# A decoder layer: two maxima over the 128 partitions move from GpSimd's library instruction to TensorE and VectorE

## The diff under test

A vector of 128 per-partition maxima is spread on the diagonal of a 128x128 tile (`ident32` times the vector, on VectorE). TensorE multiplies a matrix of ones with it, in fp32, so that every partition of the result holds all 128 values in its row; VectorE takes the row maximum from PSUM. GpSimd's two `partition_all_reduce` calls are gone. In TensorE's order the product for `gx` stands before the turning of the batch's second tile, and the one for `gu` before the first scores of the first attention. `ffn_scales` on VectorE moves from after the first attention to before it.

```diff
 # GpSimd
-            def reduce_gu():
-                pool.wait_ge(gu_ready, 1)
-                g.partition_all_reduce(gu_all[:], gu_max[:], P, bass.bass_isa.ReduceOp.max).then_inc(gu_all_ready, 1)
             def attention_inputs(b):
                 if is_first(b):
                     round_x(b, 0)
-                pool.wait_ge(gx_ready, b + 1)
-                apart(pool, pool_passed)
-                g.partition_all_reduce(gx_all[:], gx[:], P, bass.bass_isa.ReduceOp.max).then_inc(gx_all_ready, 1)
                 round_x(b, 1)
...
             attention_inputs(0)
-            reduce_gu()
             attention(0)
 # TensorE
+            def share_max(ready, count, done):
+                pe.wait_ge(ready, count)
+                te.matmul(turn_bank[:, 1, 0:P], ones[:], spread[:], start=True, stop=True).then_inc(done, 1)
             def attention_inputs(b):
...
                     last.then_inc(qkv_done, 1)
+                share_max(gx_ready, b + 1, gx_all_ready)
                 for step in range(NT + 2):
                     if step + 1 < NT:
                         turn_x(b, step + 1)
...
+                if is_first(b):
+                    pe.wait_ge(qT_copied, NT)
+                    share_max(gu_ready, 1, gu_all_ready)
 # VectorE
-                v.tensor_reduce(gu_max[:], gu[:], AX.X, ALU.max, apply_absolute_value=True).then_inc(gu_ready, 1)
-                dve.wait_ge(gu_ready, 1)
+                in_setup(v.tensor_reduce(gu_max[:], gu[:], AX.X, ALU.max, apply_absolute_value=True))
+                v.tensor_scalar(spread[:], ident32[:], gu_max[:], None, ALU.mult).then_inc(gu_ready, 1)
             def ffn_scales():
                 dve.wait_ge(gu_all_ready, 1)
+                in_setup(v.tensor_reduce(gu_all[:], turn_bank[:, 1, 0:P], AX.X, ALU.max))
...
             def attention_inputs(b):
                 scale_x(b, slice(1, NT))
-                v.tensor_reduce(gx[:], xm[:], AX.X, ALU.max).then_inc(gx_ready, 1)
+                chain.done(v.tensor_reduce(gx[:], xm[:], AX.X, ALU.max))
+                if is_first(b):
+                    dve.wait_ge(constants, 1)
+                v.tensor_scalar(spread[:], ident32[:], gx[:], None, ALU.mult).then_inc(gx_ready, 1)
...
                 dve.wait_ge(gx_all_ready, b + 1)
+                chain.done(v.tensor_reduce(gx_all[:], turn_bank[:, 1, 0:P], AX.X, ALU.max))
                 chain.done(v.reciprocal(gx_inv[:], gx_all[:]))
...
             attention_inputs(0)
+            ffn_scales()
             attention(0)
-            ffn_scales()
```

More of the change, by code:

```diff
@@ L98, in decoder_layer @@
         gx_inv = sb("gx_inv", [P, 1])
+        spread = sb("spread", [P, P])
         fw = sb("fw", [P, 3, NT])
```

## The computation

```python
def act_quant(x):
    scale = 127.0 / clip(max(abs(x), axis=-1, keepdims=True), 1e-5)
    return clip(round(x * scale), -128, 127) / scale

def bit_linear(x, W):                       # ternary weights with one scale
    s = clip(mean(abs(W)), 1e-5)
    return x @ (clip(round(W / s), -1, 1) * s).T

# attention, 16 heads of 32
xq = act_quant(x)
q, k, v = (act_quant(heads(bit_linear(xq, W))) for W in (Wq, Wk, Wv))
w = act_quant(softmax(q @ k.T / sqrt(32)))
y = act_quant(act_quant(w @ v) joined @ ternary(Wp).T)
x = layernorm(x + y)
x = layernorm(x + wkv(w_decay, u, k=x, v=ctx))
# feed-forward, 1408 hidden
h = silu((x @ gate_w.T) * gate_s) * ((x @ up_w.T) * up_s)
x = layernorm(x + (h @ down_w.T) * down_s)
```

## Baseline

| what | before |
|---|---|
| time, median of 3 runs | 1034.38 us (1033.9 to 1037.24) |
| span of the profiled execution | 1035.0 us |
| TensorE matmul busy | 647.6 us (63%) |
| VectorE busy | 740.0 us (71%) |
| ScalarE busy | 560.7 us (54%) |
| GpSimd busy | 539.8 us (52%) |
| chain that ended last, by engine | DVE 26%, issue 26%, PE 25%, POOL 13%, ACT 8% |

### One profiled run, no edit

The page is one execution under the profiler, slowest core; times in us unless marked ns, Lnnn a source line. Parts: engine busy times, 40 slices in busy tenths (PEclk is TensorE's granted clock), DMA queues, the critical chain, the costliest instruction groups (busy, mean ns, idle before and its releaser), DMA issues.

```text
span 1035.0 us, 18358 instructions
## 1 busy us (share of the span) xinstructions
PE 647.6 (63%) x5416; PEld 358.9 (35%) x5416; DVE 740.0 (71%) x1451; ACT 560.7 (54%) x1179; POOL 539.8 (52%) x793
## 2 busy tenths in 40 slices
PE   1336777204776777844576776855477777845887
PEld 0113454102334444412233444423133445423333
DVE  6376987796558897696576887598485987698124
ACT  3166886423578776513378876532368876441330
POOL 5243766463457565644255665465156766474231
PEclk9675987656898889976798877976798977976898
DMA  8800000101000000102000000102000000000001
GB/s 231 190 1 1 2 2 0 41 0 41 1 1 2 2 1 1 41 10 75 1 1 1 2 2 1 39 3 72 10 1 1 3 1 1 1 0 21 21 1 41
DMA packets 11927, 22.42 MB, mean 22 GB/s; under 512 B 1088, under 2 KB 2496, under 8 KB 11840
## 3 DMA queue, kind: packets, MB, share of 16 engines
q1 hardware_dynamic: 7056, 12.86, 3.6%
q0 software_dynamic: 2480, 4.33, 2.4%
q10 hardware_dynamic: 2304, 4.20, 1.1%
HBM read 21.51 MB, written 4.19 MB: 25 GB/s over the span
## 4 chain that ended last, share of the span: by engine, by line
DVE 26%; issue 26%; PE 25%; POOL 13%; ACT 8%; DMA 1%; ACTq 1%; DVEq 1%; POOLq 0%; SPq 0%
PE bank L984 8%; DVE neg_max L1134 5%; PE turn_bank L855 4%; DVE wide L1141 4%; PE bank L921 2%; POOL wide L441 2%; PE turn_bank L860 2%; PE bank L998 2%; POOL arena L445 2%; PE score_bank L838 2%; DVE wide L1113 2%; DVE raw_max L1105 1%; POOL arena L451 1%; POOL wide L380 1%; ACT wide L608 1%
## 5 line engine op out<-in xcount | busy, mean ns | idle before, releaser
L608 ACT ACTIVATE wide<-score_bank,exp_bias,sc 128x512 f32<-128x512 f32 x256 | 199.6, 780 | 42.5 <-POOL exp_bias L387 31.2
L380 POOL TENSOR_SCALAR wide<-wide 128x512 f16<-128x512 f32 x256 | 163.0, 637 | 66.4 <-PE turn_bank L860 23.6
L1134 DVE TENSOR_REDUCE neg_max<-score_bank 128x1 f32<-128x512 f32 x256 | 173.1, 680 | 26.5 <-PE score_bank L838 25.7
L855 PE MATMUL turn_bank<-ident,wide 128*128 128x128 f16 x1024 | 121.7, 253 | 87.6 <-ACT rows L616 80.9
L855 PEld LDWEIGHTS turn_bank<-ident,wide 128*128 128x128 f16 x1024 | 76.8, 112 | 172.4 <-ACT rows L616 90.9
L1141 DVE TENSOR_SCALAR wide<-turn_bank 128x512 f16<-128x512 f16 x256 | 106.7, 417 | 33.9 <-PE turn_bank L860 31.8
L998 PE MATMUL bank<-dT,hT 128*128 128x512 f16 x352 | 84.7, 405 | 47.1 <-DVE o_tile L1376 37.2
L984 PE MATMUL bank<-x2T,gT 128*128 128x512 f16 x352 | 91.4, 407 | 10.3 <-ACT arena L668 4.3
L860 PE MATMUL turn_bank<-v_pair,wide 128*128 128x32 f16 x2048 | 96.5, 182 | 0.0
L493 POOL TENSOR_TENSOR hT<-o_tile,hT 128x512 f16<-128x512 f32 x44 | 51.5, 1171 | 78.2 <-ACT hT L727 78.2
L984 PE MATMUL bank<-x2T,uT 128*128 128x512 f16 x352 | 85.2, 386 | 7.1 <-DVE o_tile L1367 7.1
(11 more groups left out here) (163 smaller groups left out, 1449.7 us busy)
## 6 DMA issues: line engine op xcount, KB each, us to landing
x_in<-x SPq DMA_DIRECT2D x4, 1024.0 KB, 5.3
arena<-wT SPq DMA_DIRECT2D x4, 1024.0 KB, 10.8
vT<-ctxT SPq DMA_DIRECT2D x4, 1024.0 KB, 5.3
out<-o_tile ACTq DMA_DIRECT2D x16, 256.0 KB, 2.0
gT<-gateT POOLq DMA_DIRECT2D x1, 1408.0 KB, 10.4
uT<-upT POOLq DMA_DIRECT2D x1, 1408.0 KB, 19.0
dT<-downT POOLq DMA_DIRECT2D x1, 1408.0 KB, 30.2
ds<-down_s SPq DMA_DIRECT2D x1, 256.0 KB, 13.8
```

Source lines behind the costliest of these rows:

```text
L380: g.tensor_scalar(w_int[:, k % 4, :], e_row[:, k % 2, :], QMAX, ROUND16, ALU.mult, ALU.add).then_inc(weights_rounded, 1)
L608: a.activation(e_row[:, k % 2, :], score_bank[:, k % 4, :], ACT.Exp, bias=exp_bias[:, k % 4:k % 4 + 1], scale=sc[:, at], accum_out=e_sum[: ...
L855: last = te.transpose(turn16[:, r, c * P:(c + 1) * P], w_int[:, k % 4, c * P:(c + 1) * P], ident16[:])
L1134: v.tensor_reduce(neg_max[:, k % 4:k % 4 + 1], score_bank[:, k % 4, :], AX.X, ALU.max, negate=True).then_inc(max_done, 1)
```

## Measured

Faster: a run takes 4.4% less time than it did.

The kernel after takes 991.58 us (median of 4 runs, 988.73 to 995.36), the kernel before in the same comparison 1035.81 us (4 runs, 1033.9 to 1042.81; three of them are those of the 1034.38 us above): ratio 0.9563, 95% interval 0.9523 to 0.9604, faster. That is 44.2 us between the medians; the two profiled executions are 48.1 us apart (spans 1035.0 and 986.9).

What follows compares the result with a forecast made beforehand. The prediction took the kernel as bound by chains from engine to engine, one hanging on GpSimd at every batch's start. Its terms, 35 + 7.5 + 3, about 46 us, taken from 1034.4 gave 988 us, range 979 to 999.

Steps and rivals of the forecast that it cites:

- the gaps around the call belong to it: At each batch's start, GpSimd's standstill of about 7 us on either side of the 0.38 us library instruction belongs to it.
- The rival that the gaps had another cause and would stay: Gaps around the library instruction stay, and about 1.5 us for each of five maxima is added: 1041 us; chance of slower 0.015.
- the rounding hangs on it: Second tile's rounding waits behind the library instruction, holding TensorE's turning, feed-forward slice and ScalarE's queue; VectorE idles 7.9 us more.
- Batches 2 to 4: Start of each later batch: k and v values come about 11.7 us earlier, three batches giving about 35 us.
- The price of the new way: Diagonal, fp32 product and row maximum replacing the library maximum should take about 1.5 us.
- the clock: TensorE's clock may shift the time a few us either way.
- The first batch: Scaling hardly moves, but the second tile's rounding at 40.2 can run near 23; values come about 7.5 us earlier.
- The first attention: GpSimd 6.84 us late for the first bias; earlier feed-forward scales (some 1.5 us) and TensorE's product take part back, leaving 3 us.
- The sum: Whole kernel: 35 + 7.5 + 3, about 46 us, all on the path, 1034.4 to 988 us.

## Afterwards

### Why the prediction was right

The forecast was 988 us (range 979 to 999); measured 991.58 us, 44.2 us won of the 46 forecast.

**The main cause.** Every turn of GpSimd to its library and back is a standstill that no row shows: 5.8 us from the configuration record to the call, and 7.0 us from the record behind the call to the next ordinary instruction, in the last batch. In the kernel before it held up the rounding of the batch's second tile, and with it TensorE's turning and feed-forward slice, ScalarE's queue and VectorE's k and v values. With one idle library call put back at the old place of the changed kernel, while the needed maximum still came early from TensorE and VectorE, the time was 1036.28 us, ratio to the kernel before 0.9997 (0.9971 to 1.0023): all of the gain was gone.

**That the gaps around the call belong to it.** Right, though not all of them. The forecast had about 7 us on either side; of the 7.49 us idle ahead of the call in the last batch 5.8 us were the way to the library, the rest the wait for the input. With two library calls in a row the second followed at once, and the gap behind the pair was again 7 us (6.98); the kernel took 1038.51 us. So the standstill goes with the change from ordinary to library instructions and back, and not with the count of calls. The rival that the gaps had another cause and would stay, with 1041 us, fell: the configuration records and the gaps are both gone.

**That the rounding hangs on it, and not only the maximum.** Right. A maximum 5.4 us earlier, with the rounding still held up, only made VectorE idle for 13.72 us instead of 7.90 before the first values.

**Batches 2 to 4, forecast 11.7 us each, 35 us.** Measured 11.3, 11.6 and 10.8 us, together 33.7. The price of the new way was put too low: the forecast had 1.5 us, an estimate with no row behind it, and it took 2.7, 2.1 and 2.0 us. In the last batch the diagonal was ready at 692.84, but TensorE's program waits ahead of the product for ScalarE's copy of the turned feed-forward input, which ended at 693.56; the product's weights were loaded at 693.61, and the row maximum was done at 694.51. TensorE's own first projection ran until about the same time. VectorE's scaling then met GpSimd's earlier rounding, where one small operation took 0.63 us instead of 0.21. These two, 0.5 and 0.4 us, are what the last batch fell short by. The wait for TensorE's slice, which had run after 14.19 us of idleness at a granted clock of 0.68, was 0.66 us of what was won there; the forecast named the clock only as a few us either way.

**The first batch, forecast 7.5 us.** 8.0 us at the first tile's values and 9.3 us by the fourth's. The second tile was rounded at 22.43 us instead of 40.22, as forecast (near 23). The forecast stopped at the first tile; the second tile's values came 9.59 us after the first's instead of 11.15, which made it 9.6 us there.

**The first attention, forecast 3 us.** 2.9 us in the trace, by the start of the first bias; the working behind the 3 us was not sound. It started from 6.84 us as the delay of the first bias, but that is GpSimd's idle time behind the call. The first row maxima of the scores began at 86.34, and in the kernel after the bias follows their start by 0.77 us, so the bias at 91.49 was about 4.4 us late. VectorE's earlier feed-forward scales took 1.5 us of this back (the row maxima start 14.26 us after the fourth tile's values instead of 12.79), which leaves 2.9. From 6.84 us the forecast's own deductions, 1.5 us and a product (it took 0.79 us), would leave 4.5: that it said 3 was luck. The time alone doesn't show the part: with only this maximum taken by the library again the kernel took 993.16 us (990.97 to 994.22), against 988.73 to 995.36 for the changed kernel, and in its trace the wait is 2.3 us.

**The sum.** 33.7 us, 9.3 us and 2.9 us are 45.9 us, so near to the 46 forecast because the errors cancel: the three later batches won 1.3 us less than forecast, the first 1.8 us more. The medians differ by 44.2 us and the profiled executions by 48.1 us. In the stretches from the fourth tile's values (in the first batch from the first bias) to the next batch's maximum, or to the end, the two profiles differ by 1.4, -1.8, -0.3 and 2.9 us; the change moves nothing there that is known, and the runs of each kernel lie 6.6 us (after) and 8.9 us (before) apart. So the 2 us on either side have no cause that could be shown.

**What an order alone would have brought.** With the library call kept and only moved behind the rounding of the second tile, the kernel took 1026.06 us, 10.5 us less than before, and not the 20 us expected. The 7 us behind the call then held the third tile's rounding, and TensorE, idle for 10 us, made the next 12 products in 5.01 us at a granted clock of 0.54 (mostly 1.2 GHz) instead of 2.75 us at 1.00 (2.4 GHz).

### What to carry to other kernels

Price a GpSimd library instruction by the distance between its neighbours, not by its own duration: here 0.38 us of work stood in a hole of 13 us. If it must stay, put several in a row so that they share one change there and back, and put them where nothing is waiting behind GpSimd. Where GpSimd waits for the call's data anyway, the way to the library can be hidden behind that wait, as at the once-only call (record at 78.5, data at 83.3, call at 84.27). The replacement was cheap: a maximum of 128 values over partitions cost 2.0 to 2.7 us as diagonal, product with ones and row maximum. An engine's busy share says nothing of this: GpSimd's fell by 3.4 us where the kernel won 44.

### What the runs showed of the hardware

Ordinary instructions pay more than the call does: the way back to them took 7.0 us, the way to the library 5.8 us, in the last batch, with no DMA traffic in the gap (0.00 busy share from 733.4 to 740.4). In the first batch, with the weights being loaded (206 GB/s from 20.3 to 30.1, 273 GB/s from 30.4 to 40.2), both ways took 9.8 us. That the load traffic lengthened them was not tested.

Small VectorE operations on SBUF took longer beside GpSimd's. In the kernel after, VectorE and then GpSimd in the same stretch:

```profile
39.99 1.20 DVE L1111 TENSOR_TENSOR real_max<-raw_max,fw 128x48 f32<-128x48 f32 x1
```

```profile
39.97 1.15 POOL L362 TENSOR_TENSOR v_pair<-arena,v_pair 128x512 f16<-128x512 f32 x1
```

The same operation takes 0.21 us where GpSimd is idle (at 31.72). Here it starts with GpSimd's and ends 0.07 us after it (41.19 and 41.12). The same is seen in the last batch, where it took 0.63 us (697.15 to 697.78) beside a rounding from 697.11 to 697.73; that is worth about 0.4 us in that batch's first tile. The Trainium skill, page "SBUF — State Buffer", section "SBUF: two separate sides", says that VectorE with two SBUF inputs and GpSimd lock one port pair for a whole instruction, and that the other blocks. These rows agree with that. So does a third: where VectorE's operation began 0.01 us ahead of GpSimd's (705.81 and 705.82), it took 0.21 us and GpSimd's 1.21 us instead of 1.15. No run isolated it.

The Trainium skill, page "GPSIMD Engine Reference", section "Engine selection", names GpSimd for a reduction along partitions. For this one, 128 values, the measurement differs and decides: 6.5 us from input to result by the library call in the last batch, 2.0 us by TensorE and VectorE.
